# Gated cross-attention on one Trainium2 core: the heads' probabilities turned by DMA transposes instead of on TensorE

## The chip, the cores and the metric

The kernel runs on one core of a Trainium2 chip. The metric is the device time of one execution in microseconds (us), as the median of a few runs. Profiles and traces are of one execution. The engines are named PE (TensorE), ACT (ScalarE), DVE (VectorE), POOL (GpSimd) and SP (SyncE, which only issues DMAs).

## The reference

A block with gated cross-attention and a gated feed-forward part with ternary weights, on x of 16 x 256 x 512 and a context of the same shape. The change touches the attention alone, and in it the step between the softmax and the product with V:

```python
def _L0_xattn_ref(inputs_q, inputs_kv, Wq, Wk, Wv, Wo):      # H = 16 heads of 128
    q = (inputs_q @ Wq).reshape(b, sq, H, HD) * (1.0 / np.sqrt(HD))
    k = (inputs_kv @ Wk).reshape(b, skv, H, HD)
    v = (inputs_kv @ Wv).reshape(b, skv, H, HD)
    scores = jnp.einsum('bqhd,bkhd->bhqk', q, k)
    attn = jax.nn.softmax(scores, axis=-1)
    ctx = jnp.einsum('bhqk,bkhd->bqhd', attn, v).reshape(b, sq, H * HD)
    return ctx @ Wo
...
x = x + jnp.tanh(g_xattn[0]) * _L0_xattn_ref(_layernorm(x), ctx_2048, Wq, Wk, Wv, Wo)
x = x + jnp.tanh(g_ffn[0]) * _L0_ffn_ref(_layernorm(x), w_gate, w_up, w_down, ln_weight)
```

In the product with V the keys are contracted, so the probabilities, which come out of the softmax with the queries on the partitions, must stand with the keys on the partitions: each head's 256 x 256 matrix has to be turned.

## The kernel before, in words

The attention handles 16 batches (NB) of 16 heads (NH), head after head, numbered n over all batches. Heads come in quads (`k` is the quad, `i` the head in it). To keep accuracy with 16-bit operands, each operand is split into a high and a low half in fp16, and each product is three matmuls (high by high, high by low, low by high).

Every engine runs the same sequence of head steps with its own part (`head_step` in each block), in the order written; semaphores connect the engines. In step n, PE does, in this order:

- the query projection of head n, 12 matmuls (L848);
- the turning of the probabilities of head n - 3: 8 transposes of 128 x 128 into one PSUM bank, two query tiles by two key tiles by high and low (`turn_probs`, L885);
- the scores of head n - 1, 6 matmuls (L874);
- the key projection of head n (L848);
- the values of head n - 3, 6 matmuls (`values`, L893);
- in the last head of a quad a V unit of 24 matmuls (L862), and in step 3 of a batch's first quad the output projection of the batch before, 96 matmuls (L904).

ACT takes the projections' high half (`qk_high`, L466), the values' high half (`o_high`, L470), the exponentials of head n - 2 with their row sums (`softmax`, L453), and copies the turned probabilities of head n - 3 from PSUM to the tile PT (`pt_copy`, L461). In the last batch it also sums the absolute feed-forward weights, a chunk a head (`sum_abs`, L511).

DVE takes the projections' low half (`qk_low`, L701), the values' low half (`o_low`, L707), the probabilities of head n - 2 (`probabilities`: L685 and L687 for the row sums' inverse, L691 for the high half, L695 for the low half, two tiles each, into Ps), and the row maximum of head n - 1 with its scaling (`row_max`, L678 and L680). Ps, Pf and QK have two slots each, used by turns; PT has one, and the turned probabilities and the values have one PSUM bank each.

SP issues the loads of x and the context for the batch after next, the load of the residual, the store of each batch's result, and behind the attention's loads the feed-forward weights: 12 chunks of 1 MB (L309) while the last batch runs, then two matrices of 4 MB (L314). POOL has little to do in the attention: parts of the preparation of x and the context, and at the end three reductions over the partitions for the feed-forward weights (L377).

The order of the work is written out by hand; no planner takes part. Two of the waits that the change touches are these:

```python
wait(pe, p_lo, n + 1)      # turn_probs: the low half of head n is written
wait(pe, pt_out, n + 1)    # values: the turned probabilities stand in PT
```

## Time and profile before

| what | value |
|---|---|
| median of 3 runs | 2417.05 us (2416.97 to 2422.82) |
| span of the profiled execution, first to last instruction | 2416.5 us |
| PE busy | 2231.7 us, 92% |
| DVE busy | 1652.8 us, 68% |
| ACT busy | 1315.7 us, 54% |
| POOL busy | 366.5 us, 15% |
| mean granted clock of PE, share of full speed | 0.980 |

The profiled execution has no separate time of its own beside its span, which is 0.5 us under the median of the runs. Busy time counts the instructions of an engine, and the modelled lengths of PE's matmuls overlap, so the distance between the starts of two groups tells more of PE than the length in the row. Times in a timeline count from the start of the span. The attention takes the first 1960 us or so, the feed-forward part the rest.

### The profile page before, as it was taken

The page shows a single profiled execution, that of the slowest core. Times are in us where ns is not written, and L with a number is a line of the kernel's source. Part 1 is how long each engine was busy: PE and PEld are TensorE (multiplying, and loading weights), DVE is VectorE, ACT ScalarE, POOL GpSimd, SP SyncE. Part 2 cuts the span into 40 slices and gives each one's busy share as a digit, 9 for nine tenths or more (in the row PEclk, how much of TensorE's full clock was granted, in tenths as well). Part 3 has the DMA queues.
Part 4 walks back from the last instruction along what each step waited for, and adds up shares of the span by engine and source line. Part 5 has one row for each costly group of instructions (what it writes and reads, how often), then busy time and mean ns, then how long its engine had stood idle before and what let it go on. Part 6 is the DMA issues. An engine that isn't in the chain of part 4 may idle for free. (4 is left out here: it accounts for less than half of the span.)

```text
span 2416.5 us, 54501 instructions
## 1 busy us (share of the span) xinstructions
PE 2231.7 (92%) x17216; PEld 1552.1 (64%) x17216; DVE 1652.8 (68%) x4064; ACT 1315.7 (54%) x2588; POOL 366.5 (15%) x392
## 2 busy tenths in 40 slices
PE   2279999999999999999999999999999968999997
PEld 1157686777777686867676867777776744444443
DVE  3477575766666675766665757666664768999996
ACT  4446363544445363545453635444453967777775
POOL 0100000000000000000000000000000017777774
PEclk9689999999999999999999999999999989999999
DMA  6210000000000101000000000000000640111110
GB/s 251 105 53 9 27 9 26 9 26 10 25 17 17 35 0 35 0 35 0 35 9 26 9 26 9 26 9 26 1 18 18 224 177 23 39 43 43 40 38 27
DMA packets 44986, 93.88 MB, mean 39 GB/s; under 512 B 2832, under 2 KB 2832, under 8 KB 43792
## 3 DMA queue, kind: packets, MB, share of 16 engines
q1 hardware_dynamic: 44944, 93.33, 11.0%
q8 instruction: 25, 0.41, 0.1%
q14 instruction: 17, 0.14, 0.0%
HBM read 76.55 MB, written 16.78 MB: 39 GB/s over the span
## 5 line engine op out<-in xcount | busy, mean ns | idle before, releaser
L848 PE MATMUL ps<-xcT,w_q 128*128 (+1 forms) x3072 | 378.4, 273 | 20.0 <-DVE w_q L633 20.0
L862 PE MATMUL ps<-w_v,xcT 128*128 (+1 forms) x1536 | 348.9, 384 | 34.8 <-DVE w_v L633 17.1
L848 PE MATMUL ps<-xcT,w_k 128*128 (+1 forms) x3072 | 380.7, 274 | 0.0
L466 ACT ACTIVATE QK<-ps 128x512 f16<-128x512 f32 x256 | 155.1, 606 | 361.5 <-PE ps L848 361.5
L848 PEld LDWEIGHTS ps<-xcT,w_q 128*128 (+1 forms) x3072 | 300.3, 98 | 68.6 <-issue 20.5
L904 PE MATMUL ps<-w_o,VO 128*128 128x512 f16 x1536 | 334.6, 379 | 1.9 <-DVE VO L707 1.9
L848 PEld LDWEIGHTS ps<-xcT,w_k 128*128 (+1 forms) x3072 | 301.7, 98 | 36.4
L453 ACT ACTIVATE Pf<-ps,nb_,bscl 128x256 f32<-128x256 f32 x512 | 286.0, 571 | 30.1 <-DVE nb_ L680 25.9
L862 PEld LDWEIGHTS ps<-w_v,xcT 128*128 (+1 forms) x1536 | 151.7, 99 | 209.2 <-issue 23.5
L461 ACT ACTIVATE PT<-ps 128x1024 f16<-128x1024 f16 x256 | 264.8, 1034 | 29.0 <-PE ps L885 27.5
L612 DVE SCALAR_TENSOR_TENSOR VO<-ps,VO 128x512 f32 (+1 forms) x128 | 88.1, 691 | 277.8 <-ACT VO L397 277.8
L904 PEld LDWEIGHTS ps<-w_o,VO 128*128 128x128 f16 x1536 | 150.2, 98 | 179.2 <-DVE VO L707 2.2
L695 DVE SCALAR_TENSOR_TENSOR Ps<-Pf,rinv,Ps 128x256 f16<-128x256 f32 x512 | 239.0, 508 | 9.0
L874 PE MATMUL ps<-QK 128*128 128x256 f16 x1536 | 211.2, 274 | 33.8 <-DVE QK L701 32.7
L397 ACT ACTIVATE VO<-ps 128x512 f32 (+1 forms) x128 | 76.1, 596 | 293.6 <-PE ps L862 293.6
L1425 PE MATMUL fps<-w_o,xT 128*128 128x512 bf16 x1024 | 233.2, 381 | 2.5 <-ACT xT L1191 1.5
L339 POOL TENSOR_TENSOR split<-xraw,split 128x512 f16<-128x512 f32 x32 | 40.7, 1290 | 1157.3 <-ACT split L386 1157.3
L893 PE MATMUL ps<-PT,VO 128*128 128x256 f16 x1536 | 210.2, 273 | 1.8 <-ACT PT L461 1.8
L701 DVE SCALAR_TENSOR_TENSOR QK<-ps,QK 128x512 f16<-128x512 f32 x256 | 175.7, 686 | 13.1 <-ACT QK L466 13.1
L1133 POOL TENSOR_TENSOR w_k<-hf,lnw 128x512 f32<-128x512 f32 x128 | 173.3, 1363 | 70.5 <-DVE hf L1285 70.5
L678 DVE TENSOR_REDUCE mx<-ps 128x2 f32<-128x512 f32 x256 | 175.0, 684 | 2.0 <-PE ps L874 1.5
L1425 PEld LDWEIGHTS fps<-w_o,xT 128*128 128x128 bf16 x1024 | 99.2, 98 | 117.3 <-issue 2.2
(138 smaller groups left out, 2903.4 us busy)
## 6 DMA issues: line engine op xcount, KB each, us to landing
xraw<-in_x_dram SPq DMA_DIRECT2D x16, 512.0 KB, 3.3
craw<-in_ctx_dram SPq DMA_DIRECT2D x16, 512.0 KB, 3.5
VO<-in_L_xattn_Wo_dram SPq DMA_DIRECT2D x8, 1024.0 KB, 6.9
resid<-in_x_dram SPq DMA_DIRECT2D x16, 512.0 KB, 3.4
x<-resid SPq DMA_DIRECT2D x16, 512.0 KB, 2.8
out_dram<-x1t SPq DMA_DIRECT2D x32, 256.0 KB, 2.0
x1t<-x SPq DMA_DIRECT2D x26, 256.0 KB, 2.7
w_o<-in_L_xattn_Wv_dram SPq DMA_DIRECT2D x4, 1024.0 KB, 12.0
```

What stands on the lines that cost most here:

```text
L453: last = nc.scalar.activation(Pf[:, i % 2, t, :], Sp[i % 2][:, t * S:(t + 1) * S], ACT.Exp, bias=nb_[:, i % 2, t:t + 1], scale=bscl[:, 0:1 ...
L461: nc.scalar.activation(PT[:, :, :, :].rearrange("p a t q -> p (a t q)"), PTp16[:, :], ACT.Copy).then_inc(pt_out, 1)
L678: nc.vector.tensor_reduce(mx[:, i % 2, :], Sp[i % 2][:, :].rearrange("p (t k) -> p t k", t=NT), AX.X, ALU.max).then_inc(mx_done, 1)
L695: last = nc.vector.scalar_tensor_tensor(Ps[:, i % 2, LO, t, :], Pf[:, i % 2, t, :], rinv[:, i % 2, t:t + 1], Ps[:, i % 2, HI, t, :], ALU.m ...
L701: nc.vector.scalar_tensor_tensor(QK[:, i % 2, LO, :], QKp[i % 2][:, :], PROJ_SCALE, QK[:, i % 2, HI, :], ALU.mult, ALU.subtract).then_inc( ...
L848: last = nc.tensor.matmul(QKp[i % 2][:, side * S:(side + 1) * S], w[:, pw, kt, bass.ds(h * P, P)], xcT[:, bass.ds(par, 1), side, pm, kt, : ...
L862: last = nc.tensor.matmul(MISC[t][:, :], xcT[:, bass.ds(par, 1), 1, pm, kt, t * P:(t + 1) * P].rearrange("p a q -> p (a q)"), w_view["v"][ ...
L874: last = nc.tensor.matmul(Sp[i % 2][:, t * S:(t + 1) * S], QK[:, i % 2, pq, t * P:(t + 1) * P], QK[:, i % 2, pk, S:2 * S], start=((pq, pk) ...
L893: last = nc.tensor.matmul(Op[:, 0:S], V[:, pv, kt, bass.ds(h * P, P)], PT[:, pp, kt, :], start=(kt == 0 and (pv, pp) == PAIRS[0]), stop=(k ...
L904: last = nc.tensor.matmul(MISC[t][:, :], OT[:, h, po, t * P:(t + 1) * P], wo_view[:, pw, h, :], start=(h == 0 and (po, pw) == PAIRS[0]), s ...
L1133: nc.gpsimd.tensor_tensor(z[:, i, c * CH:(c + 1) * CH], hf[:, c % 2, :], lnw[:, c * CH:(c + 1) * CH], ALU.mult).then_inc(z_done, 1)
L1425: last = nc.tensor.matmul(bank[c % 2][:, :], xT[:, i, k, :], w[:, k, c * CH:(c + 1) * CH], start=(k == 0), stop=(k == KD - 1))
```

## The change

The eight transposes on PE, their PSUM bank and ACT's copy go. In their place SP issues two DMA transposes a head, each from Ps to PT, both in SBUF: one for each tile of 128 queries, 128 partitions by 512 fp16 elements (both halves, 256 keys), four blocks of 128 x 128. For that Ps is laid out with the query tile ahead of the halves. DVE signals the low half of each tile by itself, and SP issues a tile's transpose as soon as it is written and the values of head n - 2 have been taken, which free the slot in PT. PT now has two slots, and so have the values in PSUM. The values wait for both transposes of their head. DVE waits ahead of writing a slot of Ps for the transposes of two heads before.

SP runs the heads' transposes in the order of the heads, and its loads and stores of x, context and residual stand at written places between them. The loads of the feed-forward weights move from SP to POOL, ahead of POOL's three reductions; they keep their conditions. The buffer for POOL's DMA descriptors is set to 8192.

```diff
-        Ps = sb("Ps", [P, 2, 2, NT, S], F16)
-        PT = sb("PT", [P, 2, NT, S], F16)
+        Ps = sb("Ps", [P, 2, NT, 2, S], F16)
+        PT = sb("PT", [P, 2, 2, NT, S], F16)
...
-        QKp, Sp, PTp, Op, MISC = ps[0:2], ps[2:4], ps[4], ps[5], ps[6:8]
-        PTp16 = PTp[:, :].bitcast(F16)
+        QKp, Sp, Op, MISC = ps[0:2], ps[2:4], ps[4:6], ps[6:8]
...
+        def pair_of(b, k, i):
+            return b * (NH // 2) + k * (Q // 2) + i // 2
...
-            load_c(2)
+            def turn_probs(n, slot):
+                wait(sp, pv_done, n - 1)
+                for t in range(NT):
+                    wait_apart(sp, p_lo, NT * n + t + 1, sp_passed)
+                    sp.dma_start_transpose(PT[:, slot, :, :, t * P:(t + 1) * P].rearrange("p a k q -> p (a k) q"),
+                                           Ps[:, slot, t, :, :].rearrange("p a k -> p (a k)")).then_inc(pt_in[slot], 16)
+            def turn_quad(b, k, after=(), skip=0):
+                for i in range(skip, Q):
+                    turn_probs(b * NH + k * Q + i - 2, i % 2)
+                    for at, move in after:
+                        if at == i:
+                            move()
+            def batch(b, first=False):
+                second = not (isinstance(b, int) and b >= NB - 2)
+                moves = [(1, lambda: load_x(b + 2))] if second and not first else []
+                turn_quad(b, 0, moves, 2 if first else 0)
+                if first:
+                    moves = [(0, lambda: load_c(2))]
+                else:
+                    moves = [(0, lambda: load_c(b + 2))] if second else []
+                    moves += [(1, lambda: store_x1(b - 1)), (3, lambda: load_resid(b))]
+                turn_quad(b, 1, moves)
+                with sp.Fori(2, NQ) as k:
+                    turn_quad(b, k)
+            batch(0, first=True)
             with sp.Fori(1, NB - 2) as b:
-                load_x(b + 2)
-                load_c(b + 2)
-                store_x1(b - 1)
-                load_resid(b)
+                batch(b)
             for b in (NB - 2, NB - 1):
-                store_x1(b - 1)
-                load_resid(b)
-
-            sp.wait_ge(v_done, NT * NB * NQ)
-            for m in range(3 * sh.CHUNKS):
-                j, c = sh.ORDER[m // sh.CHUNKS], m % sh.CHUNKS
-                if m >= sh.CHUNKS:
-                    sp.wait_ge(sh.abs_done, m - sh.CHUNKS + 1)
-                rows = sh.w_dram[j].shape[1] // sh.CHUNKS
-                sp.dma_start(sh.nat[0][:, c * sh.cw:(c + 1) * sh.cw].rearrange("p (t n) -> p t n", t=rows),
-                             sh.w_dram[j][:, c * rows:(c + 1) * rows, :]).then_inc(sh.chunk_in[c], 16)
-
-            sp.wait_ge(qk_done, NALL)
-            for j in (sh.UP, sh.DOWN):
-                sp.dma_start(sh.nat[j].rearrange("p (t n) -> p t n", t=sh.w_dram[j].shape[1]), sh.w_dram[j]).then_inc(sh.nat_in[j], 16)
+                batch(b)
+            for n in (NALL - 2, NALL - 1):
+                turn_probs(n, n % 2)
...
+            pool.wait_ge(v_done, NT * NB * NQ)
+            for m in range(3 * sh.CHUNKS):
+                j, c = sh.ORDER[m // sh.CHUNKS], m % sh.CHUNKS
+                if m >= sh.CHUNKS:
+                    pool.wait_ge(sh.abs_done, m - sh.CHUNKS + 1)
+                rows = sh.w_dram[j].shape[1] // sh.CHUNKS
+                nc.gpsimd.dma_start(sh.nat[0][:, c * sh.cw:(c + 1) * sh.cw].rearrange("p (t n) -> p t n", t=rows),
+                                    sh.w_dram[j][:, c * rows:(c + 1) * rows, :]).then_inc(sh.chunk_in[c], 16)
+            pool.wait_ge(qk_done, NALL)
+            for j in (sh.UP, sh.DOWN):
+                nc.gpsimd.dma_start(sh.nat[j].rearrange("p (t n) -> p t n", t=sh.w_dram[j].shape[1]), sh.w_dram[j]).then_inc(sh.nat_in[j], 16)
...
-                wait(act, p_lo, n - 1)
+                wait(act, p_lo, 2 * n - 2)
...
-            def pt_copy(n):
-                wait(act, pt_done, n + 1)
-                wait(act, pv_done, n)
-                nc.scalar.activation(PT[:, :, :, :].rearrange("p a t q -> p (a t q)"), PTp16[:, :], ACT.Copy).then_inc(pt_out, 1)
...
-                wait(dve, pt_done, n - 1)
-                for t in range(NT):
-                    last = nc.vector.tensor_scalar(Ps[:, i % 2, HI, t, :], Pf[:, i % 2, t, :], rinv[:, i % 2, t:t + 1], None, ALU.mult)
-                last.then_inc(p_hi, 1)
-                wait(dve, p_hi, n + 1)
-                for t in range(NT):
-                    last = nc.vector.scalar_tensor_tensor(Ps[:, i % 2, LO, t, :], Pf[:, i % 2, t, :], rinv[:, i % 2, t:t + 1],
-                                                          Ps[:, i % 2, HI, t, :], ALU.mult, ALU.subtract)
-                last.then_inc(p_lo, 1)
+                wait(dve, pt_in[i % 2], 16 * NT * pair)
+                for t in range(NT):
+                    nc.vector.tensor_scalar(Ps[:, i % 2, t, HI, :], Pf[:, i % 2, t, :], rinv[:, i % 2, t:t + 1], None, ALU.mult).then_inc(p_hi, 1)
+                for t in range(NT):
+                    wait(dve, p_hi, 2 * n + t + 1)
+                    nc.vector.scalar_tensor_tensor(Ps[:, i % 2, t, LO, :], Pf[:, i % 2, t, :], rinv[:, i % 2, t:t + 1],
+                                                   Ps[:, i % 2, t, HI, :], ALU.mult, ALU.subtract).then_inc(p_lo, 1)
 
...
-            def turn_probs(n, i):
-                wait(pe, p_lo, n + 1)
-                wait(pe, pt_out, n)
-                for part in (HI, LO):
-                    for kt in range(NT):
-                        for t in range(NT):
-                            at = (part * NT + kt) * S + t * P
-                            last = nc.tensor.transpose(PTp16[:, at:at + P], Ps[:, i % 2, part, t, kt * P:(kt + 1) * P], ident[:, :])
-                last.then_inc(pt_done, 1)
-
-            def values(n, h):
-                wait(pe, pt_out, n + 1)
-                wait(pe, o_lo, n)
+            def values(n, pair, h, i):
+                wait(pe, pt_in[i % 2], 16 * NT * (pair + 1))
+                wait(pe, o_lo, n - 1)
                 for kt in range(NT):
                     for pv, pp in PAIRS:
-                        last = nc.tensor.matmul(Op[:, 0:S], V[:, pv, kt, bass.ds(h * P, P)], PT[:, pp, kt, :],
+                        last = nc.tensor.matmul(Op[i % 2][:, 0:S], V[:, pv, kt, bass.ds(h * P, P)], PT[:, i % 2, pp, kt, :],
                                                 start=(kt == 0 and (pv, pp) == PAIRS[0]), stop=(kt == NT - 1 and (pv, pp) == PAIRS[-1]))
                 last.then_inc(pv_done, 1)
...
-                if live(3):
-                    turn_probs(n - 3, (i + 1) % 2)
                 if live(1):
                     scores(n - 1, (i + 1) % 2)
...
-    nc = bacc.Bacc("TRN2", target_bir_lowering=False, num_devices=1)
+    nc = bacc.Bacc("TRN2", target_bir_lowering=False, num_devices=1, dynamic_dma_scratch_size=8192)
```

## Rows read from the trace of the kernel before

**Rows 1.** The page, busy time, share and instructions of each engine, whole span
```profile
PE 2231.7 (92%) x17216; PEld 1552.1 (64%) x17216; DVE 1652.8 (68%) x4064; ACT 1315.7 (54%) x2588; POOL 366.5 (15%) x392
```

**Rows 2.** Waits of PE, 300 to 1700 us: in total, times, longest
```profile
PE ps L874 <- DVE QK L701: 8.2, 12, 0.7
```

**Rows 3.** Timeline of PE, one quad: start, length, engine, line, instruction, count
```profile
1782.99 1.47 PE L848 MATMUL ps<-xcT,w_q 128*128 128x256 f16 x12
...
1787.37 1.47 PE L848 MATMUL ps<-xcT,w_q 128*128 128x256 f16 x12
1788.68 0.61 PE L885 MATMUL ps<-ident,Ps 128*128 128x128 f16 x8
1789.12 0.82 PE L874 MATMUL ps<-QK 128*128 128x256 f16 x6
...
1791.09 0.82 PE L893 MATMUL ps<-PT,VO 128*128 128x256 f16 x6
1791.74 1.47 PE L848 MATMUL ps<-xcT,w_q 128*128 128x256 f16 x12
...
1795.47 0.82 PE L893 MATMUL ps<-PT,VO 128*128 128x256 f16 x6
...
1800.50 5.34 PE L862 MATMUL ps<-w_v,xcT 128*128 x24
```

**Rows 4.** Timeline of SP's queue, one batch to the next
```profile
807.11 0.38 SPq L243 DMA_DIRECT2D xraw<-in_x_dram  x1
...
921.32 0.37 SPq L243 DMA_DIRECT2D xraw<-in_x_dram  x1
```

**Rows 5.** Timeline of DVE and ACT beside rows 3
```profile
1787.16 0.68 DVE L678 TENSOR_REDUCE mx<-ps 128x2 f32<-128x512 f32 x1
...
1787.88 0.23 DVE L680 TENSOR_SCALAR nb_<-mx,bscl 128x2 f32<-128x2 f32 x1
1788.01 0.68 DVE L701 SCALAR_TENSOR_TENSOR QK<-ps,QK 128x512 f16<-128x512 f32 x1
1788.14 0.56 ACT L453 ACTIVATE Pf<-ps,nb_,bscl 128x256 f32<-128x256 f32 x1
...
1789.37 0.17 DVE L685 TENSOR_SCALAR ssc<-ssum 128x2 f32<-128x2 f32 x1 [0.34 <-ACT Pf L453]
...
1790.43 0.88 DVE L695 SCALAR_TENSOR_TENSOR Ps<-Pf,rinv,Ps 128x256 f16<-128x256 f32 x2
...
1791.23 0.68 DVE L678 TENSOR_REDUCE mx<-ps 128x2 f32<-128x512 f32 x1
```

**Rows 6.** Timeline of PE, first quad of a batch; idle time in brackets
```profile
807.62 0.83 PE L874 MATMUL ps<-QK 128*128 128x256 f16 x6 [0.68 <-DVE QK L701]
```

**Rows 7.** Timeline of PE, then ACT, in the last batch
```profile
1896.80 1.47 PE L848 MATMUL ps<-xcT,w_q 128*128 128x256 f16 x12
...
1901.45 1.47 PE L848 MATMUL ps<-xcT,w_q 128*128 128x256 f16 x12
...
1899.14 1.18 ACT L461 ACTIVATE PT<-ps 128x1024 f16<-128x1024 f16 x1
1900.04 2.08 ACT L511 ACTIVATE xraw<-w_v 128x2048 bf16<-128x2048 f32 x1
```

**Rows 8.** The page, DMA: queue (packets, MB, share); transfers (count, KB, us to landing)
```profile
q1 hardware_dynamic: 44944, 93.33, 11.0%
...
xraw<-in_x_dram SPq DMA_DIRECT2D x16, 512.0 KB, 3.3
...
out_dram<-x1t SPq DMA_DIRECT2D x32, 256.0 KB, 2.0
```

**Rows 9.** Timeline of SP's queue and of POOL, then a row of the DMA table
```profile
1929.33 4.42 SPq L314 DMA_DIRECT2D w_q<-in_L_ffn_w_down_dram  x1
...
1939.13 0.39 POOL L377 PARTITION_ALL_REDUCE wst<-wst  x1 [197.58 <-DVE wst L790]
...
w_k<-in_L_ffn_w_up_dram SPq DMA_DIRECT2D x1, 4096.0 KB, 14.1
```

More of the change, by code:

```diff
@@ L163, in attention @@
         ssc_done, rinv_done, p_hi, p_lo = sem("ssc_done"), sem("rinv_done"), sem("p_hi"), sem("p_lo")
-        pt_done, pt_out, pv_done, o_hi, o_lo = (sem(n) for n in ("pt_done", "pt_out", "pv_done", "o_hi", "o_lo"))
+        pv_done, o_hi, o_lo = (sem(n) for n in ("pv_done", "o_hi", "o_lo"))
+        pt_in = [sem(f"pt_in{slot}") for slot in range(2)]
         y_done, y_out = sem("y_done"), sem("y_out")
-        dve_passed, pool_passed = sem("dve_passed"), sem("pool_passed")
+        dve_passed, pool_passed, sp_passed = sem("dve_passed"), sem("pool_passed"), sem("sp_passed")
         block = ctx.enter_context(nc.Block())
@@ L466, in qk_high, with o_high @@
                 nc.scalar.activation(QK[:, i % 2, HI, :], QKp[i % 2][:, :], ACT.Copy, scale=PROJ_SCALE).then_inc(qk_hi, 1)
-            def o_high(n, h):
+            def o_high(n, h, i):
                 wait(act, pv_done, n + 1)
-                nc.scalar.activation(OT[:, bass.ds(h, 1), HI, :].rearrange("p a q -> p (a q)"), Op[:, 0:S], ACT.Copy,
+                nc.scalar.activation(OT[:, bass.ds(h, 1), HI, :].rearrange("p a q -> p (a q)"), Op[i % 2][:, 0:S], ACT.Copy,
                                      scale=1.0 / PROB_SCALE).then_inc(o_hi, 1)
@@ L483, in head_step @@
                             act.wait_ge(wo_lo, CHUNKS)
-                    o_high(n - 4, back(k, i, 4))
+                    o_high(n - 4, back(k, i, 4), i)
                 if live(2):
                     softmax(n - 2, i % 2)
-                if live(3):
-                    pt_copy(n - 3)
                 if quad0 and i == 3 and not last_batch:
@@ L680, in row_max, with probabilities @@
                 nc.vector.tensor_scalar(nb_[:, i % 2, :], mx[:, i % 2, :], bscl[:, 1:2], None, ALU.mult).then_inc(nb_done, 1)
-            def probabilities(n, i):
+            def probabilities(n, pair, i):
                 wait(dve, exp_done, n + 1)
@@ L726, in head_step @@
                 if live(4):
-                    o_low(n - 4, back(k, i, 4))
+                    o_low(n - 4, back(k, i, 4), i)
                 if live(2):
-                    probabilities(n - 2, i)
+                    probabilities(n - 2, pair_of(b, k, i - 2), i)
                 if live(1):
@@ L799, in finish @@
                     n = NALL + lag
-                    o_low(n - 4, NH - 4 + lag)
+                    o_low(n - 4, NH - 4 + lag, lag)
                     if lag < 2:
-                        probabilities(n - 2, n % 2)
+                        probabilities(n - 2, n // 2 - 1, n % 2)
                     if lag < 1:
@@ L951, in head_step @@
                 if live(3):
-                    values(n - 3, back(k, i, 3))
+                    values(n - 3, pair_of(b, k, i - 3), back(k, i, 3), i + 1)
                 if quad0 and i == 1 and not last_batch:
@@ L972, in finish @@
                     output_heads(NB - 1, 0, 4 * lag, 4 * lag + 4, tenant)
-                    values(n - 3, NH - 3 + lag)
+                    values(n - 3, (n - 3) // 2, NH - 3 + lag, lag + 1)
                 output_heads(NB - 1, 0, 4 * LAG, NH, tenant)
```

10 lines of the change are left out of this document (3 added, 7 removed).

## The prediction

> **What bounds the kernel now.** I read the page's busy row first, then the waits of PE in the steady stretch, then PE's timeline over one quad of heads, then the other engines beside it. PE is busy for 92% of the span [rows 1], and from 300 to 1700 us it waits for another engine 12 times, 0.7 us at most, 8.2 us in all [rows 2]: in attention it is full. The reader should see the same in one quad [rows 3]: a head without a V unit takes 1791.74 - 1787.37 = 4.37 us, and its parts follow each other without a hole: query projection 1.31, turning the probabilities 0.44 (1788.68 to 1789.12), scores, key projection, values. Every fourth head has a V unit of 5.2 us behind it. A batch takes 921.32 - 807.11 = 114.2 us [rows 4].
>
> Behind PE another ring is nearly as long [rows 5]: row maximum at 1787.16, its scaling at 1787.88, the exponentials on ACT from 1788.14, the row sums' inverse on DVE from 1789.37, the two halves of the probabilities up to about 1791.25, and the next row maximum at 1791.23. DVE works in order, so no row maximum passes the probabilities before it: this ring takes 4.07 us a head, whatever PE does.
>
> **The change part by part.**
>
> TensorE's turns go. 256 blocks of 8 transposes, 0.445 us each by the starts of neighbouring groups [rows 3] (the 0.61 in the row is the modelled length, which overlaps the next group): 114 us, all on the path. That is the most there is to win.
>
> The ring takes part of it back. A light head on PE becomes 4.37 - 0.445 = 3.93 us, less than the ring's 4.07. In the second head of a quad the scores began at 1789.12; with two turns fewer since the V unit they could begin at 1788.23, but they need QK's low half, which DVE writes from 1788.01 to 1788.69 [rows 3, 5]. Nothing in that chain gets shorter, since it starts with the V unit's end. So PE waits 0.5 us there, and in each of the two further heads 4.07 - 3.93 = 0.14. A quad keeps 4 x 0.445 - 0.5 - 0.28 = 1.0 us. In the first quad of a batch PE waited already 0.68 us for the same row [rows 6]: the two turns before it give nothing, so that quad keeps some 0.4 less, of which the 16 transposes of x give most back, as they let DVE catch up. I take 3.9 us a batch, 58 us for 15.
>
> ACT loses 256 evictions of 1.03 us. Over 15 batches that is worth nothing: ACT is the one that waits. In the last batch it is the bound: 12 heads take 4.65 us (1896.80 to 1901.45) with the 2.1 us of L511 beside the eviction [rows 7]. Without it (0.90 from start to start) ACT has 3.75 us of work and the ring sets 4.07: 0.58 x 12 = 7 us, and with the last batch's other quad 8. Sum of both: -66 us.
>
> DVE's four instructions on Ps stay; they signal per tile, and the low half of tile 0 is ready 0.44 us ahead of tile 1 (half of L695's 0.88, rows 5). Cost 0 to 0.05 us a head on the ring (at most 13 us in all; I take 0, by rows 5, where neighbouring DVE instructions that wait for each other stand 0.03 us apart). The second PSUM bank for the values removes only a wait that the trace does not show.
>
> The transposes on SP. Two DMAs a head, 128 KB each, 512 in all. What counts is the time D from the end of tile 1's low half to the landing of its transpose, against the room that values leave. Now the low half ends at 1791.23 and the values of that head start at 1795.47 [rows 3, 5]: 4.24 us. Afterwards the scores start where QK's low half ends (1788.69), the probabilities end 2.54 us behind that, and the values come 6.35 - 0.445 + 0.14 = 6.05 us behind the scores' start. Room: 6.05 - 2.5 = 3.5 us. Two heads of a quad have the V unit between the two points and 5.2 us more.
>
> The trace shows no transpose by DMA, so D is bounded from both sides. Lower end: a plain transfer. 44944 packets of 2.08 KB took 11.0% of 16 engines' span, 95 ns each [rows 8]. A 256 KB store is 8 packets on each engine, 0.76 of its 2.0 us, so 1.24 us is fixed. 128 KB is then 0.38 + 1.24 = 1.6, with 0.4 of issue [rows 4] D = 2.0. Upper end: the rows of a 128-column block are 256 bytes; as packets at the same 95 ns they are 32 on each engine, 3.0 us a DMA, two behind each other: -0.44 + 0.4 + 6.1 + 1.24, D = 7.3. (Written in pieces of 32 bytes it would be eight times as many packets and the kernel several times as long; a few in a hundred.) I take D = 3.3, somewhat nearer to the plain transfer, because the bytes are few and the engines idle in this stretch. It fits into 3.5: cost 0.
>
> What each microsecond above 3.5 costs: PE waits ahead of values, and the scores and projections queued behind it wait too, and with them ACT and DVE. Two heads of each quad pay, as the V unit covers the other two: 2 x 64 = 128 us for 1 us. The gain is gone at D = 3.5 + 66/128 = 4.0. The margin is thin.
>
> The Trainium skill has a rule that speaks against the change. "VectorE: DVE Perf Modes", section The three transpose paths, gives 1309 ns for one 128x128 block turned by DMA, against 390 ns on TensorE. Each DMA here has four blocks, so as an estimate from that page it would take 5.2 us and D, with two behind each other, 11.6; the trace of before holds no transpose by DMA that could confirm or refute it. By that rule the kernel would be slower in the manner of the second rival.
>
> SP's other transfers. SP now issues in order with the transposes. The loads of x, context and residual and the store are each placed behind a turn by whose time their condition holds: load_x, at 807.11 now [rows 4], goes out about 3 us later, behind the turn ahead of it. They land in 2 to 3.5 us, and are needed tens of us later: 0. The 12 chunks and the two 4 MB loads of the feed-forward weights move to POOL. POOL has then to issue both 4 MB loads before its reductions at 1939.13; SP issued the second in 4.4 us [rows 9]. If POOL takes no more than the 10 us between 1929 and 1939, this costs nothing; if it waits until 8 MB have gone (14.1 us for the first), it costs 18 us once, as DVE and ACT wait for the reductions. Their traffic also runs beside the last batch's transposes. I take +6 for both, bounds 0 and 25.
>
> Sum: 2416.5 - 66 + 6 = 2356.5 on the profile's span; the median of the runs is 2417.05, 0.5 more, so 2357. A measurement of this kernel tells 0.3%, 7 us, from no change.
>
> **The rivals.**
>
> 1. The transposes land too late (slower). SP is an issuing engine like others; if it takes not 0.4 but 1.9 us for a DMA, as one that has to write out many small pieces could (the 4 MB load held it 4.4 us, rows 9), the second issue ends 3.4 us behind the low half, and D = 5.0. 1.5 x 128 = 192: 2549. It is slower from D = 4.1 on. For it: D needs two DMAs in series within 3.5 us. Against: plain DMAs leave SP after 0.4.
>
> 2. The DMA engines are too slow on 256 byte rows: D = 7.3, 3.8 x 128 = 486: 2843. PE would wait for PT in every light head. For it: the price per packet in rows 8 is for 2 KB. Against: a small packet need not take as long as a large one.
>
> 3. Only the size cancels, D = 4.0: 2417.
>
> 4. The ring is no bound, as scores wait for less than I reckon: all 114 us come, 2303 plus 6. Against: the stall in rows 6 shows PE waiting for this very chain.
>
> **How the numbers follow.** Forecast 0.46, with its own range 2335 to 2395 (ring terms, D up to 3.8, POOL's 0 to 25); rival 1 0.24; rival 2 with worse 0.20; rival 3 0.06; rival 4 0.04. Faster is 0.46 + 0.04 = 0.50, within 0.3% 0.06, slower 0.44. The range must reach into rival 2, since leaving out both slow rivals would leave out 0.44: 2335 to 2860 leaves out some 0.15.
>
> **What would show it.** PE's timeline without L885, light heads at 4.07 instead of 4.37; the waits of PE naming QK's low half at the scores, some 0.5 us once a quad. PE waiting ahead of values for a DMA means that D is over 3.5. The landing of the transposes in the DMA table gives D: near 2 to 3 us by the forecast. SP's row for one issue tells rival 1 (1.9 us) from rival 2 (0.4 us issue, late landing). The last batch should have heads of 4.07 us. A batch of 110.3 us is the forecast, 114 no change, 122 rival 1. The forecast is wrong if batches are longer than 112 us.

## The result and the profile after

The changed kernel takes 2457.34 us (median of 4 runs, 2454.41 to 2458.51) against 2417.45 for the kernel before on the same chip (4 runs, 2416.97 to 2422.82). The ratio is 1.0156, with a 95% interval of 1.0143 to 1.017: slower. The forecast was 2357 us and faster; the time lies inside the range of 2335 to 2860, near none of the rivals' times.

The page of the changed kernel, busy time of each engine, then the DMA totals and queues (packets, MB, share of 16 engines), then the transposes' row (count, median us from issue to landing):
```profile
PE 2171.8 (88%) x15168; PEld 1426.3 (58%) x15168; DVE 1633.2 (67%) x4064; ACT 1077.7 (44%) x2332; POOL 374.9 (15%) x406
...
DMA packets 320441, 161.03 MB, mean 66 GB/s; under 512 B 281360, under 2 KB 281360, under 8 KB 319248
...
q1 hardware_dynamic: 316080, 139.54, 23.2%
q0 software_dynamic: 4320, 20.97, 2.6%
...
PT<-Ps SPq DMA_TRANSPOSE x512, 2.4
```
Beside [rows 1], PE has lost 2048 instructions and ACT 256: the turns are gone, as the change says. PE's busy share fell from 92% to 88%, though, so it waits where it did not.

Where in time? The output projections of the first and of the last of the 15 regular batches, and the last group of all, are marks that every kernel here has. From their starts I work out the period of a batch (last less first, by 14) and the length of the stretch behind them:

| kernel | first | last | a batch | final group | last stretch |
|---|---|---|---|---|---|
| before | 246.96 | 1843.91 | 114.07 | 1946.05 | 102.1 |
| after | 250.73 | 1842.83 | 113.72 | 1984.84 | 142.0 |

A regular batch gained 0.35 us, where 3.9 was forecast. The last stretch, which holds most of the last batch, became 40 us longer, where -8 for the ring and +6 for the loads were forecast. Together with 3.8 us until the first mark and 0.7 less behind the final group: 3.8 - 14 x 0.35 + 39.9 - 0.7 = 38.1, the difference of the spans (2454.6 less 2416.5). The first mark moves by itself between traces: it stands at 243.91 in b_pool (below), which up to there does the same work as the kernel before, so the 3.8 are not reckoned to the change. So there are two questions: what fills the last stretch, and what ate the 3.5 us of each batch.

**The last stretch.** Waits of PE in the changed kernel, 1840 to 2010 us (in total, times, longest), the costliest row:
```profile
PE ps L903 <- DMA PT<-Ps: 36.5, 7, 9.2
```
Seven waits for a turned tile take 36.5 us. Transposes and DMA queues in the changed kernel, 1870 to 1990 us:
```profile
q0 software_dynamic: 4320, 20.97, 52.8%
...
PT<-Ps SPq DMA_TRANSPOSE x28, 6.0
```
q0 carries 21 MB of feed-forward weights with 52.8% of the DMA engines' time, and a transpose in this stretch lands after 6.0 us at the median. The rows of SP's line (count, ns of issue at least, median and most; then landing) have it for the steady stretch of 300 to 1840 us:
```profile
L301 SPq DMA_TRANSPOSE PT<-Ps x436: 1188/1189/2109, 307.2 to 1837.4; - x146
...
DMA to landing us min/median/max: 2.4/2.4/4.1
```
and for 1870 to 1990 us:
```profile
DMA to landing us min/median/max: 2.4/6.0/22.4
```
Timeline of PE in the last batch of the changed kernel (start, length, engine, line, instruction, idle time before it):
```profile
1893.75 1.46 PE L903 MATMUL ps<-PT,VO 128*128 128x256 f16 x6 [9.24 <-DMA PT<-Ps]
1895.00 2.77 PE L868 MATMUL ps<-xcT,w_q 128*128 128x256 f16 x12
1897.56 1.49 PE L894 MATMUL ps<-QK 128*128 128x256 f16 x6
```
Windows of the two kernels over this stretch (us; busy time of PE, PEld, DVE, ACT, POOL with counts; granted clock, DMA share, GB/s), after first and then before:
```profile
1843.00:1985.00 142.00, 98.77 (x631) 65.41 (x630) 57.21 (x164) 57.18 (x114) 11.54 (x17) 0.86 0.69 184
```
```profile
1844.00:1946.00 102.00, 94.46 (x751) 67.82 (x749) 57.35 (x162) 68.90 (x130) 1.16 (x3) 1.00 0.54 193
```
A second price is read here. Behind a wait of 9.24 us the 12 matmuls of a projection take 1897.56 - 1895.00 = 2.56 us, twice the 1.31 of [rows 3], at a granted clock of 0.50 (1895.0 to 1897.5 us): that is the lower of TensorE's two clock levels, 1.2 instead of 2.4 GHz. The clock was down before that wait already: PE's work since 1880.49 us, behind a wait of 4.40 us for QK's low half, has the granted clock of 0.50 too. Over the stretch the granted clock is 0.86 instead of 1.00, and PE is busy for 98.8 us with 631 instructions where it was 94.5 us with 751.

**A regular batch.** Waits of PE in the changed kernel, 300 to 1840 us:
```profile
PE ps L894 <- DVE QK L721: 52.3, 65, 2.3
PE ps L903 <- DMA PT<-Ps: 1.0, 2, 0.5
```
In the kernel before it was 8.8 us in 13 waits over the same window (8.2 in 12 up to 1700 us, [rows 2]). PE waits 52.3 us for QK's low half, as forecast in kind, but up to 2.3 us at once. The longest kind, 2.0 to 2.3 us, comes 13 times, once in the first quad of a batch. Timeline of PE in the changed kernel, where [rows 6] had 0.68:
```profile
811.70 0.83 PE L894 MATMUL ps<-QK 128*128 128x256 f16 x6 [2.31 <-DVE QK L721]
```
What DVE does in those microseconds, first in the changed kernel and then in the kernel before (timelines of ACT, DVE and POOL, in order of time):
```profile
806.22 1.15 ACT L417 ACTIVATE split<-xraw 128x512 f16<-128x512 f32 x2
...
806.89 2.51 DVE L713 TENSOR_SCALAR Ps<-Pf,rinv 128x256 f16<-128x256 f32 x2 [0.15 <-DVE rinv L709]
806.93 2.32 POOL L357 TENSOR_TENSOR split<-xraw,split 128x512 f16<-128x512 f32 x2 [79.94 <-ACT split L417]
```
```profile
802.87 1.03 ACT L461 ACTIVATE PT<-ps 128x1024 f16<-128x1024 f16 x1
...
803.42 0.62 DVE L691 TENSOR_SCALAR Ps<-Pf,rinv 128x256 f16<-128x256 f32 x2
803.77 1.16 ACT L386 ACTIVATE split<-xraw 128x512 f16<-128x512 f32 x2
804.07 1.86 DVE L695 SCALAR_TENSOR_TENSOR Ps<-Pf,rinv,Ps 128x256 f16<-128x256 f32 x2
804.49 2.45 POOL L339 TENSOR_TENSOR split<-xraw,split 128x512 f16<-128x512 f32 x2 [82.57 <-ACT split L386]
```
DVE's pair of high halves takes 2.51 us beside POOL, and 0.62 without it. In the kernel before POOL's split of the next x began 1.07 us behind DVE's high halves and met the low halves, which took 1.86 us instead of 0.88 [rows 5]. There ACT evicted a turned tile first, 0.90 us from its start to the start of ACT's own part of the split (802.87 to 803.77). Now the eviction is gone, ACT ends its part that much earlier against DVE, and POOL begins 0.04 us behind DVE's high halves. The loss to the meeting grew from 0.98 to 1.89 us, in the very ring that sets the end in this quad: in the kernel before one of DVE's two instructions was held (the second low half, 1.46 instead of 0.48 us), now both are (1.35 and 1.24 instead of 0.35).

The later quads go as forecast but for one thing. Timeline of PE in the changed kernel, a quad from its first projection to its V unit:
```profile
873.01 1.47 PE L868 MATMUL ps<-xcT,w_q 128*128 x12
...
876.95 1.47 PE L868 MATMUL ps<-xcT,w_q 128*128 x12
878.90 0.83 PE L894 MATMUL ps<-QK 128*128 128x256 f16 x6 [0.48 <-DVE QK L721]
879.57 1.47 PE L868 MATMUL ps<-xcT,w_k 128*128 x12
881.13 0.83 PE L903 MATMUL ps<-PT,VO 128*128 128x256 f16 x6
...
887.73 1.47 PE L868 MATMUL ps<-xcT,w_k 128*128 x12
889.17 0.82 PE L903 MATMUL ps<-PT,VO 128*128 128x256 f16 x6
890.03 5.35 PE L882 MATMUL ps<-w_v,xcT 128*128 x24
```
The quad takes 890.03 - 873.01 = 17.02 us, against 17.51 in [rows 3] and 16.5 forecast. The second head's scores stand 1.95 us behind their projection's start instead of 1.31 (0.64, forecast 0.5). But values stand 1.56 us (879.57 to 881.13) and 1.44 us (887.73 to 889.17) behind the key projection's start instead of 1.31: 0.25 and 0.13 us for a landing, too short to be listed among the waits above. The timelines of DVE and of SP's queue at the same place:
```profile
876.51 0.88 DVE L716 SCALAR_TENSOR_TENSOR Ps<-Pf,rinv,Ps 128x256 f16<-128x256 f32 x2
```
```profile
877.08 2.58 SPq L301 DMA_TRANSPOSE PT<-Ps  x2
```
The low half of tile 1 ends at 877.39. SP issues one transpose in 1.19 us (the median in the row above), so the second begins at 877.08 + 2.58 - 1.19 = 878.47, 1.08 us behind its data; it lands 2.4 us later, and values start 0.26 behind that, at 881.13. So D, up to PE's start, is 3.74 us, and the room (unhindered start 879.57 + 1.31 = 880.88) was 3.49: the prediction's 3.5.

### The profile page after: what moved, and what is told of

Read it like the earlier page. It is cut to its first block and busy times, and to the rows that moved or that the text cites. A ratio compares the mean times of both kernels' runs of the same rounds, so it can differ in the third digit from the quotient of the medians.

```text
span 2454.6 us, 51727 instructions
## 1 busy us (share of the span) xinstructions
PE 2171.8 (88%) x15168; PEld 1426.3 (58%) x15168; DVE 1633.2 (67%) x4064; ACT 1077.7 (44%) x2332; POOL 374.9 (15%) x406
## 3 DMA queue, kind: packets, MB, share of 16 engines
q1 hardware_dynamic: 316080, 139.54, 23.2%
## 5 line engine op out<-in xcount | busy, mean ns | idle before, releaser
L868 PE MATMUL ps<-xcT,w_k 128*128 (+1 forms) x3072 | 390.7, 279 | 0.0
L903 PE MATMUL ps<-PT,VO 128*128 128x256 f16 x1536 | 215.8, 278 | 55.2 <-DMA PT<-Ps 51.3
L716 DVE SCALAR_TENSOR_TENSOR Ps<-Pf,rinv,Ps 128x256 f16<-128x256 f32 x512 | 224.6, 480 | 0.0
L894 PEld LDWEIGHTS ps<-QK 128*128 128x128 f16 x1536 | 142.4, 99 | 124.6 <-DVE QK L721 102.4
L903 PEld LDWEIGHTS ps<-PT,VO 128*128 (+1 forms) x1536 | 140.1, 99 | 105.1 <-issue 54.1
L713 DVE TENSOR_SCALAR Ps<-Pf,rinv 128x256 f16<-128x256 f32 x512 | 183.3, 400 | 24.9 <-DVE rinv L709 12.1
```

The source lines that it names most:

```text
L713: nc.vector.tensor_scalar(Ps[:, i % 2, t, HI, :], Pf[:, i % 2, t, :], rinv[:, i % 2, t:t + 1], None, ALU.mult).then_inc(p_hi, 1)
L716: nc.vector.scalar_tensor_tensor(Ps[:, i % 2, t, LO, :], Pf[:, i % 2, t, :], rinv[:, i % 2, t:t + 1], Ps[:, i % 2, t, HI, :], ALU.mult, AL ...
L868: last = nc.tensor.matmul(QKp[i % 2][:, side * S:(side + 1) * S], w[:, pw, kt, bass.ds(h * P, P)], xcT[:, bass.ds(par, 1), side, pm, kt, : ...
L894: last = nc.tensor.matmul(Sp[i % 2][:, t * S:(t + 1) * S], QK[:, i % 2, pq, t * P:(t + 1) * P], QK[:, i % 2, pk, S:2 * S], start=((pq, pk) ...
L903: last = nc.tensor.matmul(Op[i % 2][:, 0:S], V[:, pv, kt, bass.ds(h * P, P)], PT[:, i % 2, pp, kt, :], start=(kt == 0 and (pv, pp) == PAIR ...
```

## The experiments

Twelve kernels ran in three groups, each group beside the kernel before on its own chip (medians of before: 2418.22, 2417.84, 2417.06). The table has what was worked out from each as above; the texts that follow each name what it tells apart.

| kernel | median us | ratio [95%] | a batch | last stretch |
|---|---|---|---|---|
| a_noload | 2412.35 | 0.998 [0.997, 0.999] | 113.6 | 100.3 |
| b_pool | 2419.93 | 1.001 [1.0, 1.002] | 114.07 | 105.4 |
| a_poolwait | 2431.61 | 1.006 [1.0039, 1.0081] | 112.00 | 145.2 |
| a_byhalf | 2431.57 | 1.0062 [1.0044, 1.008] | 112.29 | 141.4 |
| a_shortmax | 2434.22 | 1.0067 [1.005, 1.0084] | 112.30 | 144.8 |
| b_shortmax | 2413.92 | 0.9985 [0.9975, 0.9994] | 113.98 | 102.2 |
| a_reorder | 2433.5 | 1.006 [1.0039, 1.0081] | 112.20 | 145.0 |
| a_all | 2403.31 | 0.9938 [0.9922, 0.9955] | 110.37 | 141.7 |
| h_after | 2414.62 | 0.9989 [0.9979, 0.9998] | 113.58 | 102.9 |
| h_all | 2367.05 | 0.98 [0.9783, 0.9816] | 110.38 | 103.0 |
| a_order_only | 2538.24 | 1.0502 [1.0485, 1.052] | 119.13 | 146.5 |
| b_poolwait | 2408.47 | 0.9965 [0.9955, 0.9975] | 113.45 | 102.1 |

### The weight loads beside the last batch

a_noload is the changed kernel with the feed-forward weights' loads cut to a sixteenth of their columns; the rest of the weights isn't loaded, and the scale comes from a constant.
```diff
-                nc.gpsimd.dma_start(sh.nat[j].rearrange("p (t n) -> p t n", t=sh.w_dram[j].shape[1]), sh.w_dram[j]).then_inc(sh.nat_in[j], 16)
+                nc.gpsimd.dma_start(sh.nat[j].rearrange("p (t n) -> p t n", t=sh.w_dram[j].shape[1])[:, :, 0:sh.w_dram[j].shape[2] // 16],
+                                    sh.w_dram[j][:, :, 0:sh.w_dram[j].shape[2] // 16]).then_inc(sh.nat_in[j], 16)
```


> The changed kernel with the feed-forward weight loads cut to a sixteenth of their columns (and the weight scale taken from a constant, the sum of absolute values scaled down), so the result is that of other weights. Theory: the whole loss of the changed kernel sits behind the last batch's output projection of the batch before (142.0 us from there to the last output matmuls, 102.1 before), because the transposes share the 16 DMA engines with 20 MB of loads. Then that stretch falls to some 95 us and the kernel takes 2405 to 2415. Rival: each transpose is simply too slow, loads or not; then the kernel stays above 2440.

Measured: 2412.35 us, 45 under the changed kernel. The last stretch is 100.3 us, and the transposes of 1870 to 1960 us have, in the line's own row:
```profile
DMA to landing us min/median/max: 2.4/2.4/8.0
```
So nearly all of the 40 us go with the traffic of the weights. PE still waits for a transpose twice here, 5.7 us in all, and the stretch is 1.8 us under the kernel before, not 8.

b_pool is the kernel before with all the same loads, the 12 chunks and the two of 4 MB (shown below), moved from SP to POOL in their full size, and with the change's descriptor buffer.
```diff
-            sp.wait_ge(qk_done, NALL)
-            for j in (sh.UP, sh.DOWN):
-                sp.dma_start(sh.nat[j].rearrange("p (t n) -> p t n", t=sh.w_dram[j].shape[1]), sh.w_dram[j]).then_inc(sh.nat_in[j], 16)
+            pool.wait_ge(qk_done, NALL)
+            for j in (sh.UP, sh.DOWN):
+                nc.gpsimd.dma_start(sh.nat[j].rearrange("p (t n) -> p t n", t=sh.w_dram[j].shape[1]), sh.w_dram[j]).then_inc(sh.nat_in[j], 16)
```


> The kernel before with one part of the change alone: the feed-forward weight loads issued by POOL, ahead of its three reductions, and the descriptor buffer set to 8192. Theory (sharing with the transposes): nothing to share, so 2417 to 2420. Rival (POOL's own loads are slow or hold up its reductions): 2430 to 2457, with PE's last stretch at 115 to 142 us.

Measured: 2419.93 us, 1.7 over the kernel before. The last stretch of its trace is 105.4 us, 3.3 longer. So the queue that the loads are on explains at most 3 of the 40 us; what costs is that transposes which PE awaits run beside the loads. That the two share the 16 DMA engines is the likely way (52.8% of their time went to the loads), but no run separates it from another way of hindering each other.

h_after turns the last 15 heads on PE again, as the kernel before does, and leaves the first 241 to the DMA.
```diff
+        FIRST = (NB - 1) * NH + 1
...
+            def turn_on_pe(n, i):
+                wait(pe, p_lo, NT * n + 2)
+                wait(pe, pt_out, n - FIRST + 1)
...
+                            last = nc.tensor.transpose(PTp16[:, at:at + P], Ps[:, i, t, part, kt * P:(kt + 1) * P], ident[:, :])
+                last.then_inc(pt_done, 1)
```


> The changed kernel with the heads of the last batch (241 to 255) turned on TensorE and copied by ACT as before, into a PSUM bank that is free there; all others by DMA. Theory (the loss is the transposes' contention with the weight loads in the last batch): PE's last stretch falls from 142 us to about 102, the time to 2412 to 2420. Rival (the stretch is long for the loads' or POOL's sake): above 2440.

Measured: 2414.62 us with a last stretch of 102.9: the 40 us are back by the heads alone, with all the loads in place and on POOL's queue. This is the third answer to the first question: neither the loads alone nor the transposes alone make the stretch long. What is left is the regular batches' gain: 0.1%.

### The 3.5 us of a regular batch

a_poolwait holds POOL's part of the split of x until the low halves of that head are written, so that it meets neither the high nor the low halves.
```diff
-            def split_x_low(b):
+            def split_x_low(b, behind=None):
+                if behind is not None:
+                    pool.wait_ge(p_lo, behind)
...
-                split_x_low(b + 1)
+                split_x_low(b + 1, NT * (NH * b - 1))
```


> The changed kernel with one more wait: POOL's low half of x waits until DVE has written the probabilities of that step. Theory: in the first quad of each batch POOL's two instructions of 2.3 us lie on DVE's high half of the probabilities (0.62 us becomes 2.51), and PE waits 2.31 us for it; without it 14 x 1.6 to 2.3 us come back: 2425 to 2435. Rival: DVE has slack there and PE waits for something behind it: 2457.

Measured: 2431.61 us, 1.72 us less a batch. Timelines of PE and then of POOL in this kernel at the place of the 2.31 us:
```profile
798.53 0.83 PE L896 MATMUL ps<-QK 128*128 128x256 f16 x6 [0.91 <-DVE QK L723]
```
```profile
796.70 2.27 POOL L359 TENSOR_TENSOR split<-xraw,split 128x512 f16<-128x512 f32 x2 [81.28 <-DVE Ps L718]
```
POOL now waits for Ps, and PE's stall is 0.91 instead of 2.31 us. What POOL meets instead is cheaper but not free: the scaling of the row maximum takes 0.73 instead of 0.23 us beside it, while the row maximum itself keeps its 0.68. b_poolwait is the same wait in the kernel before, where POOL met the low halves only:
```diff
-                split_x_low(b + 1)
+                split_x_low(b + 1, NH * b - 1)
```

> The kernel before with the wait of POOL until DVE has written the step's probabilities. The wait of 0.68 us in each batch's first quad should go: 14 x 0.7, 2407 to 2412. It shows what that wait is worth without the change.

Measured: 2408.47 us, 0.62 us less a batch. The meeting cost the kernel before too, but a third as much: the difference of 1.1 us a batch, 16 in 15 batches, is what the change added without touching either instruction. It also means that 0.62 of the 1.72 us is no gain of the DMA transposes: the kernel before can have it too.

a_byhalf lets one DMA turn the high halves of both tiles and the other the low halves. The first is then issued while DVE writes the low halves, and the second doesn't queue behind it.
```diff
-                for t in range(NT):
-                    wait_apart(sp, p_lo, NT * n + t + 1, sp_passed)
-                    sp.dma_start_transpose(PT[:, slot, :, :, t * P:(t + 1) * P].rearrange("p a k q -> p (a k) q"),
-                                           Ps[:, slot, t, :, :].rearrange("p a k -> p (a k)")).then_inc(pt_in[slot], 16)
+                for part, written in ((HI, p_hi), (LO, p_lo)):
+                    wait_apart(sp, written, NT * n + 2, sp_passed)
+                    sp.dma_start_transpose(PT[:, slot, part, :, :, :].rearrange("p t k q -> p (t k) q"),
+                                           Ps[:, slot, part, :, :].rearrange("p t k -> p (t k)")).then_inc(pt_in[slot], 16)
```


> The changed kernel with each transpose taking one half (high or low) of both query tiles instead of both halves of one tile: the first can go out 0.9 us earlier, so the second waits for no issue (1.19 us each) and lands 2.4 us behind the low half instead of 3.5. Theory A (landing at the edge of the room of 3.5 us, values wait 0.25 us once a quad and 0.3 in the last head): 1 to 1.5 us a batch and 10 to 15 in the last batch, 2420 to 2435. Theory B (the ring of row maximum, exponentials and probabilities bounds the heads anyway, the wait moves from the values to the scores): only the last batch gains, 2440 to 2450.

Measured: 2431.57 us, 1.43 us less a batch. Timeline of PE in this kernel, a quad without its first head's middle:
```profile
858.30 1.47 PE L868 MATMUL ps<-xcT,w_q 128*128 x12
...
862.23 1.47 PE L868 MATMUL ps<-xcT,w_q 128*128 x12
864.18 0.83 PE L894 MATMUL ps<-QK 128*128 128x256 f16 x6 [0.47 <-DVE QK L721]
864.84 1.47 PE L868 MATMUL ps<-xcT,w_k 128*128 x12
866.15 0.82 PE L903 MATMUL ps<-PT,VO 128*128 128x256 f16 x6
866.81 1.47 PE L868 MATMUL ps<-xcT,w_q 128*128 x12
868.21 0.83 PE L894 MATMUL ps<-QK 128*128 128x256 f16 x6
...
870.84 1.47 PE L868 MATMUL ps<-xcT,w_q 128*128 x12
872.33 0.83 PE L894 MATMUL ps<-QK 128*128 128x256 f16 x6
...
874.97 1.24 PE L882 MATMUL ps<-w_v,xcT 128*128 x5
```
Values stand 1.31 us behind the key projection again (864.84 to 866.15), the scores 0.64 late in the second head and 0.09 and 0.18 in the two further ones (1.40 and 1.49 instead of 1.31): these are the forecast's 0.5, 0.14 and 0.14. The quad takes 16.67 us, near the 16.5 of the forecast. The last stretch did not move (141.4): an earlier issue doesn't help where the engines are busy with other bytes.

Is the ring through DVE the limit behind all of this? a_shortmax and b_shortmax take the row maximum over a quarter of the columns, after and before; so the maximum isn't that of the whole row.
```diff
-                nc.vector.tensor_reduce(mx[:, i % 2, :], Sp[i % 2][:, :].rearrange("p (t k) -> p t k", t=NT), AX.X, ALU.max).then_inc(mx_done, 1)
+                nc.vector.tensor_reduce(mx[:, i % 2, :], Sp[i % 2][:, :].rearrange("p (t k) -> p t k", t=NT)[:, :, 0:S // 4], AX.X, ALU.max).then_inc(mx_done, 1)
```


> The changed kernel with the row maximum taken over a quarter of each row (the result would stay right only where no overflow follows from it): DVE's instruction falls from 0.68 to about 0.3 us, and the ring of row maximum, exponentials and probabilities from 4.07 to some 3.7 us a head, below PE's 3.93. Ring theory: PE's waits at the scores (52 us from 300 to 1840 us) fall by half or more, 25 to 40 us less: 2415 to 2430. Rival (the landing of the transposes bounds the light heads): the wait moves to the values and the kernel stays within 10 us of 2457.

> The kernel before with the same shortened row maximum (a quarter of each row). Ring theory: there PE needs 4.37 us a head and the ring only 4.07, so nothing but the 0.68 us wait in the first quad of a batch can go, and some of ACT's bound in the last: 2408 to 2417. Rival (DVE is as much the bound in the kernel before): 2380 to 2395.

Measured: 2434.22 and 2413.92 us, 1.42 and 0.09 us less a batch. Before the change a shorter ring gains nearly nothing, after it it does. Waits of PE in a_shortmax, 300 to 1812 us:
```profile
PE ps L903 <- DMA PT<-Ps: 25.8, 56, 1.0
PE ps L894 <- DVE QK L721: 24.5, 13, 1.9
```
The 52.3 us of waits ahead of scores became 24.5, but 25.8 appeared ahead of values: as the scores come earlier, so do the values, and the landing is late. One limit takes the place of the other at once. Both theories hold in part, and the time lies outside what either gave.

a_reorder is a_byhalf with DVE's work of a head in another order: high halves, next row maximum, low halves. The ring of the prediction then no longer holds the low halves.
```diff
-                    probabilities(n - 2, pair_of(b, k, i - 2), i)
+                    prob_high(n - 2, pair_of(b, k, i - 2), i)
                 if live(1):
...
                     row_max(n - 1, (i - 1) % 2)
+                if live(2):
+                    prob_low(n - 2, i)
```


> The changed kernel with transposes by halves as in a_byhalf, and on DVE the row maximum of head n-1 moved between the high and the low halves of the probabilities of head n-2: 0.85 us leave the ring (4.07 becomes 3.2, under PE's 3.93), but the low half, and with it the second transpose, comes 0.95 us later, in a room of 3.5 us for a landing of 2.4. Ring theory: PE's waits at the scores fall by 30 us or more against a_byhalf (2431.6): 2390 to 2402. Rival (the later low half makes the values wait in every light head): 2430 or more.

Measured: 2433.5 us, 0.09 us a batch under a_byhalf: the gain that was expected did not come. The timelines of PE and then of DVE in a_reorder, and last DVE in the changed kernel, say why:
```profile
858.95 1.47 PE L874 MATMUL ps<-xcT,w_q 128*128 x12
```
```profile
862.44 0.68 DVE L700 TENSOR_REDUCE mx<-ps 128x2 f32<-128x512 f32 x1
...
863.29 0.88 DVE L718 SCALAR_TENSOR_TENSOR Ps<-Pf,rinv,Ps 128x256 f16<-128x256 f32 x2
864.09 0.68 DVE L723 SCALAR_TENSOR_TENSOR QK<-ps,QK 128x512 f16<-128x512 f32 x1
```
```profile
878.16 0.69 DVE L721 SCALAR_TENSOR_TENSOR QK<-ps,QK 128x512 f16<-128x512 f32 x1
```
The row maximum does come earlier, but QK's low half, for which PE waits, begins 864.09 - 858.95 = 5.14 us behind the V unit's end (the projection that follows it on PE starts at 858.95); in the changed kernel it was 878.16 - 873.01 = 5.15. Both the maximum and the low halves stand ahead of it in either order. So the second head's wait, the largest of a later quad, follows from DVE's work since the V unit's end taken together, and the order of those two does not change it.

a_all is a_reorder with a_poolwait's wait:
```diff
-                split_x_low(b + 1)
+                split_x_low(b + 1, NT * (NH * b - 1))
```

> a_reorder and the wait of a_poolwait on POOL together. If the collision of POOL with DVE in each batch's first quad is a loss of its own: another 20 us less than a_reorder, 2370 to 2382. If the reordering already gives DVE the slack to take it: the same as a_reorder within 5 us. The last batch keeps its loss of some 30 us in both.

Measured: 2403.31 us, 110.37 us a batch: 1.83 under a_reorder, as a_poolwait gave 1.72. The losses add up, but the time is 21 us above the expected 2370 to 2382, which had counted on a_reorder's gain and on a shorter last stretch; "the same as a_reorder" fell too. 110.37 is the period that the forecast had (110.3), but it is reached with POOL's meeting of the kernel before taken away as well. Like with like, against b_poolwait, the change is worth 113.45 - 110.37 = 3.1 us a batch and not 3.9.

a_order_only is the changed kernel with DVE's new order alone: the low halves, on which both transposes wait here, end later by the 0.85 us of the maximum and its scaling (862.44 to 863.29 above). Against the changed kernel:
```diff
                 if live(2):
-                    probabilities(n - 2, pair_of(b, k, i - 2), i)
+                    prob_high(n - 2, pair_of(b, k, i - 2), i)
...
+                if live(2):
+                    prob_low(n - 2, i)
```

> The changed kernel with only the row maximum moved ahead of the low half of the probabilities; the transposes stay by query tile. The ring is 0.85 us shorter, the low half ends 0.95 us later, and the second transpose still lands 3.5 us behind it, now in a room of some 2.6 us. By the prediction's price for a landing past the room, 128 us for each microsecond: 2457 - 30 + 115, about 2540. If only one head a quad pays, 2480 to 2500. If landings have no such price, 2430.

Measured: 2538.24 us. Waits of PE, 300 to 1918 us:
```profile
PE ps L909 <- DMA PT<-Ps: 80.8, 89, 2.6
```
A batch takes 119.13 us, 5.41 over the changed kernel, where the prediction's price (eight heads of a batch pay each microsecond above the room) gives 8 x 0.85 = 6.8. Against a_reorder, where the same order meets transposes that are in time, it is 6.93; in a quad of this kernel the values stand 1.12 and 0.99 us later than unhindered, 4 x 2.11 = 8.4 a batch. So the mechanism of the price, and with it of rival 1, is shown, at 0.8 of the price; the changed kernel only stood a quarter of a microsecond past its edge. The whole time of 2538 us is nearer to the expected 2540 than the reasoning deserves: the expected -30 for the ring did not come (a_reorder), and the +115 for the landing was too high, by some 28 (16 x 5.41 = 87).

### A version that beats both

h_all is a_all with the last 15 heads turned on PE as in h_after:
```diff
+        FIRST = (NB - 1) * NH + 1
...
+                if last_batch and not quad0:
+                    turn_on_pe(n - 3, (i + 1) % 2)
```

> a_all (2403.3) with the last batch's heads turned on TensorE. If the three losses (ring, POOL's collision, contention in the last batch) are separate and add up: a_all less 28 to 32 us, 2370 to 2377, 2% under the kernel before. If part of a_all's gain came from the last batch: above 2385.

Measured: 2367.05 us (2365.31 to 2371.34), a little under the expected 2370 to 2377 and 0.980 [0.9783, 0.9816] of the kernel before, 110.38 us a batch and a last stretch of 103.0. Waits of PE, 300 to 1780 us:
```profile
PE ps L920 <- DVE QK L741: 30.7, 67, 0.6
```
What is left is in the main the forecast's own term, the wait for QK's low half: 67 waits of 0.46 us on average. b_poolwait, the best without the DMA transposes, is 41 us behind.

## Why the prediction was wrong

The direction was wrong by one large term and a set of smaller ones; step by step:

- **TensorE's turns, -114 us.** Right: 2048 instructions and 256 evictions are gone, and nothing else came to PE.
- **The ring takes part back.** Right in kind, too small in size: 0.64 us in the second head (0.5 forecast), 0.09 and 0.18 in the further heads once the landing is out of the way (0.14 each), so that a quad gained 17.51 - 16.67 = 0.84 us and not 1.0. The reason given for the 0.5, that the chain starts with the V unit's end and does not get shorter, is what a_reorder showed. All corrections together (a_all) give 3.7 us a batch, near the sum's 3.9, but by luck in part: 0.62 of it is POOL's meeting of the kernel before, and 3.1 is the change's own, 0.8 less than forecast. The ring of the three later quads accounts for 3 x 0.16 = 0.5 of that.
- **"ACT loses 256 evictions ... worth nothing".** This step failed: ACT's lost evictions cost 16 us, of the 26 that a_poolwait gives back in 15 batches. That ACT was idle anyway was true, and no gain came. But what ACT issues next came earlier against DVE's work (0.04 us behind DVE's high halves, not 1.07 us), and released POOL onto DVE's longest link: 1.72 us a batch in a_poolwait, of which 0.62 was there before. [Rows 6] showed a stall in this quad, and the prediction took it for the ring alone. It did not ask what POOL did at that time.
- **The transposes on SP, D = 3.3 in a room of 3.5.** The room was right (3.49), D was mis-sized: 3.74. Both parts were off: issue takes 1.19 us, not 0.4, so the second DMA begins 1.08 us behind its data; and landing takes 2.4 us from issue, where the lower bound had 1.6 for a plain transfer. 0.25 us over the room in one head of a quad and 0.13 in another cost 1.43 us a batch, 21 in all (a_byhalf). Taking a value near the plain transfer without a row for the issue was the choice that failed here; the bounds and the warning that the margin is thin held, and the price of 128 us for 1 us was right in kind and a fifth too high (a_order_only).
- **The last batch, -8 us.** Failed, at -1.8 even without most of the loads (a_noload): PE waits there for transposes (5.7 us) as well. No run shows what makes those two late.
- **The weights' traffic beside the last batch's transposes, +6, at most 25.** This is the term that turned the sign: +45 between a_noload and the changed kernel, 42 of it in the last stretch. The upper bound of 25 rested on POOL's late reductions (18 us), and had no price worked out for a transpose that lands late, though the step before had just worked out that each late microsecond is paid in full. SP's own queue in the kernel before showed 4 MB landing in 14.1 us [rows 9], and those 14 us are a measure of how long a transfer may have to stand beside them. POOL's part of the step was in order (b_pool, +1.7).
- **Rivals.** Rival 1 named SP's issue as the suspect and was right in that: 1.19 us, between its 1.9 and the forecast's 0.4, and its mechanism is what a_order_only shows. Its time was not met. Rival 2's price was too high. The queue's share gives it: 23.2% of 16 x 2454.6 is 9111 us of engine time; less the 4253 of before (11.0% of 16 x 2416.5) without the 1021 of the weights (2.6%), 5880 us are left for 512 x 544 = 278528 packets under 512 B, 21 ns each and not 95. Rival 3 (a size that cancels, 2417) is not what happened, though h_after alone looks like it: behind two removable losses a batch takes 110.37 us. Rival 4 fell, as the ring does bind.

A batch is thus reckoned up against the forecast's 3.9: 0.35 us measured, 1.1 added by the new meeting with POOL, 1.43 for the landing, together 2.9. Of the last 1.0, half is the ring in the three later quads, which took more than forecast; the other half lies in the first quad, and no run splits it up. (Taking POOL's whole 1.72 makes 3.5, but counts a loss that the kernel before had too.)

## What to carry to other kernels

When work moves from a full engine to a DMA that this engine then awaits, look at the place with the heaviest other traffic first, not at the steady state: the steady landing was 2.4 us in 1540 us of the kernel, and the loss came from the 142 us where 21 MB of weights were under way. There a few units of work can stay on the old engine (h_after, 15 of 256 heads, 43 us). And when an engine loses work that "costs nothing", list what it releases earlier and which engine that then disturbs.

## What the runs showed of the hardware

- SP's issue of a transpose of 128x512 f16 takes 1.19 us, 436 times with 1.188 at the least; a plain load takes 0.38 [rows 4]. From issue to landing it takes 2.4 us in a quiet stretch. The Trainium skill ("VectorE: DVE Perf Modes", section The three transpose paths) has 1309 ns for one block through the DMA path; by that, as an estimate, the four blocks of one DMA would take 5.2 us, and the prediction's estimate of D by it was 11.6. Landing is measured at 2.4 and D at 3.74, so the price doesn't go by blocks here, and the measurement decides.
- Beside 21 MB of loads on another queue the same transpose lands after 6.0 us at the median and 22.4 at most. With a sixteenth of the loads it is back at 2.4 at the median.
- Behind waits of 4.40 and 9.24 us for data TensorE worked on at the lower clock (granted 0.50; 2.56 us for 12 matmuls, not 1.31), so these waits cost more than their own length. All waits of the last stretch are 42.9 us against 4.6 before, and 15 turns fewer save some 7; of its 40 us some 8 are then left, which are the clock's by this reckoning, an estimate.
- POOL can hold DVE: 2.51 us for a pair of instructions that takes 0.62, beside 2.32 us of POOL. It depends on the instruction: the row maximum kept its 0.68 us beside POOL in a_poolwait. The Trainium skill ("SBUF — State Buffer", section Who interferes with whom) says that DVE and POOL share a pair of ports when DVE runs in a 2-port mode, which a tensor_scalar can enter, and that whichever issues first gets the pair for its whole instruction while the other is fully blocked. The trace agrees that DVE is held for a whole instruction: the pair's two instructions end at 808.24 and 809.40, each 0.15 us behind the end of one of POOL's (808.09 and 809.25). That the order of issue decides is not shown: the records have DVE's first instruction start 0.04 us ahead of POOL's, and DVE was the one held.
